# Row work of layers 2 and 3 hung on later tiles, and a fifth buffer for the split adjacency tiles, in a four-layer graph network

### Which function is being tuned?

```python
def _L2_gnn_ref(x, adj, weight):
    adj_hat = adj + jnp.eye(n, dtype=adj.dtype)
    d_inv_sqrt = (jnp.sum(adj_hat, axis=1) + 1e-08) ** (-0.5)
    support = d_inv_sqrt[:, None] * adj_hat * d_inv_sqrt[None, :]
    return jax.nn.relu(jnp.matmul(jnp.matmul(support, x), weight))

def _L3_gnn_ref(x, adj, embed, layer, embed_bias, layer_bias):
    def log_map_zero(y): n = _norm(y); return jnp.arctanh(jnp.clip(n, 0.0, MAX_TANH)) * y / n
    def exp_map_zero(v): n = _norm(v); return jnp.tanh(n) * v / n
    def h_add(x, y):     # a Moebius sum: scalars per row from x.y, |x|^2, |y|^2
        ...
    def h_mul(x, W): return exp_map_zero(log_map_zero(x) @ W)
    h = h_add(h_mul(x, embed), embed_bias[None, :])
    neigh = exp_map_zero(adj @ log_map_zero(h))
    out = h_mul(jnp.concatenate((x, neigh), axis=1), layer)
    return h_add(out, layer_bias[None, :])

h = jnp.maximum(_layernorm(x, axis=-1), 0.0); x = x + _L0_gnn_ref(h, adj, ...)
h = jnp.maximum(_layernorm(x, axis=-1), 0.0); x = x + _L1_gnn_ref(h, ..., adj, ...)
h = jnp.maximum(_layernorm(x, axis=-1), 0.0); x = x + _L2_gnn_ref(h, adj, ...)
h = jnp.maximum(_layernorm(x, axis=-1), 0.0); x = x + _L3_gnn_ref(h, adj, ...)
```

### Which lines change?

The constants that say on which tile the row work hangs are written out, and nearly all are larger. ScalarE's squares in front of the turn, and those of hv in both layers, stand at other offsets. hi and lo have five buffers in place of four for layers 2 and 3; a placeholder of three tiles' room in SBUF is gone. The last quarters of blocks 0 and 1 of layer 3 are worked on in alternation in place of one after the other. On GpSimd the root of the next block's layer norm goes ahead of the second logarithm map of the block.

```diff
+DEEP = 5
...
-TURNS += grouped(2, of_blocks(2, range(2), range(QUARTERS - 1))) + grouped(2, of_blocks(2, range(2), [QUARTERS - 1]))
+TURNS += grouped(2, of_blocks(2, range(2), range(QUARTERS - 1))) + [of_blocks(2, range(2), [QUARTERS - 1])]
...
-PACE2, PACE3 = 1.08, 0.98
-LOGS_US, LOG_MAP_US, MIX_US = 1.8, 7.2, 7.8
 TAKE_SUMS, WEIGH = LAG, LAG + 2
-TURN_H, EMBED_H, TAKE_PQ2, DOT2 = 18, 20, 22, 24
-_sq1 = TURN_H * PACE2 + 0.8
-LOGS2 = at_step(_sq1 + LOGS_US, PACE2)
...
-MOBIUS3 = at_step(_sq2 + MIX_US - 0.8, PACE3)
-assert max(LATE2, MOBIUS3) + 4 < POST_STEPS
+TURN_H, EMBED_H, LOGS2, TAKE_PQ2, DOT2, TANH2, MOBIUS2, LOGS2B, LATE2 = 20, 23, 24, 26, 28, 33, 38, 49, 53
+TAKE_PQ3, TANH3, LOGS3, W3, TANH3B, MOBIUS3 = 9, 14, 18, 23, 33, 38
...
-        sb("room", [P, 3, R4, F])
+        hi_more = sb("hi_more", [P, ROWS], F32R)
+        lo_more = sb("lo_more", [P, ROWS], F32R)
...
+        HI = [hi[:, i, :] for i in range(BUFS)] + [hi_more[:, :]]
+        LO = [lo[:, i, :] for i in range(BUFS)] + [lo_more[:, :]]
...
-                a_hi, a_lo = hi[:, n % BUFS, :], lo[:, n % BUFS, :]
+                a_hi, a_lo = HI[n % DEEP], LO[n % DEEP]
...
-                if n < BUFS:
+                if n < DEEP:
                     act.wait_ge(et_used, ESTEPS)
                 else:
-                    act.wait_ge(spent, STEPS + n - BUFS + 1)
-                act.activation(hi[:, n % BUFS, :].rearrange("p (r m) -> p r m", r=R4), src, ACT.Copy)\
+                    act.wait_ge(spent, STEPS + n - DEEP + 1)
+                act.activation(HI[n % DEEP].rearrange("p (r m) -> p r m", r=R4), src, ACT.Copy)\
                    .then_inc(hi_done, 1)
...
             def post2(s, j):
-                if j == TURN_H - 1:
+                if j == TURN_H:
                     act.wait_ge(hw_ready, s + 1)
                     squares(hw, sq1, sq1_ready, 0)
-                if j == TURN_H:
+                if j == TURN_H + 1:
                     squares(hw, sq1, sq1_ready, 1)
-                if j == TURN_H + 1:
+                if j == TURN_H + 2:
                     take_hT(s)
...
-                if j == MOBIUS2 + 3:
+                if j == MOBIUS2 + 6:
                     act.wait_ge(mixed, s + 1)
                     squares(hv, sq3, sq3_ready, 0)
-                if j == MOBIUS2 + 4:
+                if j == MOBIUS2 + 7:
                     squares(hv, sq3, sq3_ready, 1)
...
-                if j == W3 + 3:
+                if j == W3 + 6:
                     act.wait_ge(w_ready, s + 1)
                     squares(hv, sq2, sq2_ready, 0)
-                if j == W3 + 4:
+                if j == W3 + 7:
                     squares(hv, sq2, sq2_ready, 1)
...
-                dve.tensor_tensor(lo[:, n % BUFS, :].rearrange("p (r m) -> p r m", r=R4), src,
-                                  hi[:, n % BUFS, :].bitcast(F32).rearrange("p (r m) -> p r m", r=R4), ALU.subtract)\
+                dve.tensor_tensor(LO[n % DEEP].rearrange("p (r m) -> p r m", r=R4), src,
+                                  HI[n % DEEP].bitcast(F32).rearrange("p (r m) -> p r m", r=R4), ALU.subtract)\
                    .then_inc(lo_done, 1)
...
             def post2(s):
-                root(3, s)
                 pool.wait_ge(sq1_ready, s + 1)
                 ch = Chain(s * PER2)
                 log_map(ch, sc0[:, :], sq1[:, :], s * 2 + 1)
                 mix(ch, sq2[:, :], y2[:, 0:1], sc0[:, :], s + 1, s + 1, s + 1)
+                if s < BLOCKS - 1:
+                    root(3, s + 1)
                 pool.wait_ge(sq3_ready, s + 1)
                 log_map(ch, sc1[:, :], sq3[:, :], s * 2 + 2, s_ready, s + 1)
...
             pool.wait_ge(y2_done, 2)
+            root(3, 0)
             for s in range(0, BLOCKS):
                 post2(s)
```

More of the change, by code:

```diff
@@ L12 @@
 import itertools
-import math
 from contextlib import ExitStack
@@ L107 @@
 POST_STEPS = 2 * TILES
-def at_step(us, pace):
-    return math.ceil(us / pace)
-PACE2, PACE3 = 1.08, 0.98
-LOGS_US, LOG_MAP_US, MIX_US = 1.8, 7.2, 7.8
 TAKE_SUMS, WEIGH = LAG, LAG + 2
-TURN_H, EMBED_H, TAKE_PQ2, DOT2 = 18, 20, 22, 24
-_sq1 = TURN_H * PACE2 + 0.8
-LOGS2 = at_step(_sq1 + LOGS_US, PACE2)
[L121 to L132, removed]
-MOBIUS3 = at_step(_sq2 + MIX_US - 0.8, PACE3)
-assert max(LATE2, MOBIUS3) + 4 < POST_STEPS
+TURN_H, EMBED_H, LOGS2, TAKE_PQ2, DOT2, TANH2, MOBIUS2, LOGS2B, LATE2 = 20, 23, 24, 26, 28, 33, 38, 49, 53
+TAKE_PQ3, TANH3, LOGS3, W3, TANH3B, MOBIUS3 = 9, 14, 18, 23, 33, 38
 GROUPS = TILES // R4
```

### What did one profiled run look like?

One profiled execution on the slowest core, in us unless ns is written; L12 is line 12 of the kernel. 1 busy time (PEld: TensorE's weight loads), 2 busy tenths in 40 slices (PEclk: granted clock), 3 DMA queues, 4 the chain that ended last, 5 costly groups with the idle time before them and its releaser, 6 DMA issues.

```text
span 1482.5 us, 22886 instructions
## 1 busy us (share of the span) xinstructions
PE 1305.4 (88%) x8326; PEld 1106.2 (75%) x8326; DVE 1173.0 (79%) x1993; ACT 1062.3 (72%) x1916; POOL 387.8 (26%) x887
## 2 busy tenths in 40 slices
PE   5377998999948998899899899999999999999991
PEld 3266776888837988898888888777778777778881
DVE  3879996688779999999999477777777776777772
ACT  3457777676758998999898566767666667777762
POOL 0001002000000101101110103655555543565445
PEclk9678998999978999999999999999999999999996
DMA  9999975888844444444444547464755556657530
GB/s 328 401 368 364 345 279 202 312 324 320 335 185 171 171 171 171 157 170 158 149 165 171 227 171 283 154 249 166 279 204 200 206 197 250 250 234 281 217 113 14
DMA packets 80144, 337.66 MB, mean 228 GB/s; under 512 B 3616, under 2 KB 12960, under 8 KB 73376
## 3 DMA queue, kind: packets, MB, share of 16 engines
q1 hardware_dynamic: 68752, 315.11, 56.4%
q10 hardware_dynamic: 11280, 21.11, 3.8%
HBM read 313.13 MB, written 23.07 MB: 227 GB/s over the span
## 4 chain that ended last, share of the span: by engine, by line
PE 39%; DVE 33%; POOL 13%; DMA 5%; ACT 4%; issue 4%; SPq 3%; POOLq 0%; ACTq 0%
PE TP L554 6%; PE TP L642 6%; POOL ps L1409 6%; DVE ring L1296 5%; DVE ring L1286 5%; PE OT L576 4%; DVE R L1292 4%; PE OT L578 4%; DMA ring<-in_adj_dram 4%; PE OT L577 4%; PE OT L665 3%; PE OT L666 3%; PE OT L667 3%; DVE e_beside L1296 3%; DVE e_beside L1286 2%
## 5 line engine op out<-in xcount | busy, mean ns | idle before, releaser
L1134 DVE TENSOR_TENSOR lo<-TP,hi 128x512 fp32r<-128x512 f32 x352 | 240.1, 688 | 104.1 <-ACT hi L851 102.8
L703 PE MATMUL OT<-H,ET 128*128 128x128 f32 x2048 | 286.6, 284 | 39.0 <-ACT ET L962 37.7
L703 PEld LDWEIGHTS OT<-H,ET 128*128 128x128 f32 x2048 | 253.1, 195 | 62.9 <-ACT ET L962 59.0
L851 ACT ACTIVATE hi<-TP 128x512 fp32r<-128x512 f32 x352 | 207.6, 594 | 124.7 <-PE TP L554 123.0
L1087 DVE TENSOR_TENSOR lo<-TP,hi 128x512 fp32r<-128x512 f32 x256 | 172.8, 687 | 68.1 <-ACT hi L781 65.5
L781 ACT ACTIVATE hi<-TP 128x512 fp32r<-128x512 f32 x256 | 151.9, 597 | 104.1 <-PE TP L642 94.6
L554 PE MATMUL TP<-idf,ring 128*128 128x128 f32 x1408 | 210.9, 272 | 0.0
L554 PEld LDWEIGHTS TP<-idf,ring 128*128 128x128 f32 x1408 | 175.3, 140 | 46.3 <-issue 0.2
L642 PE MATMUL TP<-idf,ring 128*128 128x128 f32 x1024 | 160.8, 282 | 21.7 <-DMA ring<-in_adj_dram 21.7
L642 PEld LDWEIGHTS TP<-idf,ring 128*128 128x128 f32 x1024 | 133.7, 146 | 60.6 <-DMA ring<-in_adj_dram 17.3
L962 ACT ACTIVATE ET<-TP 128x512 f32<-128x512 f32 x256 | 144.0, 633 | 12.7 <-PE TP L688 12.5
(11 more groups left out here) (181 smaller groups left out, 2703.1 us busy)
## 6 DMA issues: line engine op xcount, KB each, us to landing
ring<-in_adj_dram SPq DMA_DIRECT2D x124, 2048.0 KB, 8.7
ring<-at_scratch SPq DMA_DIRECT2D x20, 2048.0 KB, 8.1
at_scratch<-ring ACTq DMA_DIRECT2D x20, 1024.0 KB, 7.6
ring<-in_adj_dram SPq DMA_DIRECT2D x4, 1024.0 KB, 8.5
H<-in_L_gnn_inlayer_dram SPq DMA_DIRECT2D x2, 1024.0 KB, 7.9
e_beside<-in_L_gnn_inlayer_dram SPq DMA_DIRECT2D x2, 1024.0 KB, 12.8
out_dram<-X SPq DMA_DIRECT2D x8, 256.0 KB, 7.2
W<-in_L_gnn_W_dram ACTq DMA_DIRECT2D x1, 128.0 KB, 4.1
```

The costliest lines, as they stand in the source:

```text
L703: mm = pe.matmul(OT[i // R4][:, r * P:(r + 1) * P], ET[:, g % BUFS, k, :], H[:, g * R4 + k, :], start=(g == 0 and k == 0), stop=(g == GROU ...
L851: act.activation(hi[:, n % BUFS, :].rearrange("p (r m) -> p r m", r=R4), src, ACT.Copy)\
L1134: dve.tensor_tensor(lo[:, n % BUFS, :].rearrange("p (r m) -> p r m", r=R4), src, hi[:, n % BUFS, :].bitcast(F32).rearrange("p (r m) -> p r ...
```

### What were the times without the change?

| | |
|---|---|
| time, median of 3 runs | 1485.85 us (1483.5 to 1486.87) |
| the profiled execution's own time | 1484.3 us |
| its span in the trace | 1482.5 us |
| TensorE matmul busy | 1305.4 us, 88% |
| VectorE busy | 1173.0 us, 79% |
| ScalarE busy | 1062.3 us, 72% |
| GpSimd busy | 387.8 us, 26% |
| DMA | 337.66 MB, 228 GB/s over the span |

### Did it help?

Change in run time: -0.18%.

The kernel after takes 1482.18 us (median of 20 runs, 1479.51 to 1484.89) against 1484.79 us for the kernel before beside it (20 runs): a ratio of 0.9982, 95% interval 0.9975 to 0.9989. That is 2.6 us, or 0.18%, faster. The profiled execution has a span of 1481.2 us.

The account below looks back on a forecast made before the run. The prediction took TensorE's 21.3 us of idle time in layers 2 and 3 to bound the gain. From 1485.85 us it subtracted 11 us won and added 4 us for a longer end: 1479 us, range 1472 to 1488.

Parts of the forecast that it names:

- TensorE sets the pace, and its idle 21.3 us bound the gain: Layers 2 and 3, 860 to 1440 us: TensorE busy 558.68 of 580 us; idle 12.4 and 8.9 us bounds the gain.
- Waits of ScalarE, VectorE and TensorE in layer 2 make the idle time, and later tiles take them away: Layer 2 row work: ScalarE waits 15.8 and 9.7 us, VectorE 9.1, TensorE 5.4; these should nearly vanish.
- three tiles later: Row work: the squares and turn of hw hang three tiles later, so waits should nearly vanish in layer 2.
- 11 of the 21.3 us are won: Passes of layers 2 and 3: 11 us of TensorE's 21.3 us idle time won, the larger part in layer 2.
- VectorE's wait for be: VectorE stands 9.1 us for GpSimd's be; among the waits that should nearly vanish in layer 2.
- The Möbius step beside the next block's scaling eats some of it: Layer 2 on VectorE: the step falls beside the next block's scaling and adding, a burst eating some gain; no separate size.
- The fifth buffer does little: Buffers for hi and lo: little effect, since a natural tile still waits for its transposes in four PSUM buffers.
- The end gets 4 us longer, through the seven tiles: End of layer 3: alternation delays block 0 seven tiles, carried to block 6's mix on GpSimd; block 7 starts 4 us later.
- the 7.1 us foreseen: Block 6's second mix on GpSimd, layer 3: start moves from 1443.50 to about 1450.6, after the last tiles.

### Why the direction of the prediction was right and its size was not

The prediction said 1479 us, 6.9 us faster, with 0.68 for faster by over 0.2% and 0.16 for within 0.2%. The kernel became 2.6 us faster, 0.18%, inside the range given (1472 to 1488) and just inside the bounds of "within 0.2%", not the outcome it held likeliest. Two terms were mis-sized, both the same way: the time won in the tiles was 7.9 us and not 11, and the end grew by 5.0 us and not 4. The larger miss is the first: it expected a smaller part of the gain in layer 3, and behind tile 288 time was lost.

**The main cause.** Two large pieces nearly cancel. The row work of layer 2 stopped holding up TensorE: from tile 0 to tile 288 the kernel takes 332.73 us where it took 342.02, 9.3 us less. The end behind the last tile grew from 30.91 to 35.95 us, 5.0 us more, and tiles 288 to 511 of layer 3 take 1.4 us more. With the layer 2 part alone (its nine tile numbers, the offsets of its squares and the moved root) in the kernel before, the time fell by 6.7 us (ratio 0.9956, 0.9941 to 0.9972) and the end kept its 31.0 us. With the two last quarters of layer 3's blocks 0 and 1 put back one after the other in the kernel after, the end went back to 31.98 us.

In what follows hw is a block's layer-norm output, which ScalarE squares and TensorE turns, hv the result of its Möbius step, be and sc scalars per row from GpSimd, and rs the root in the layer norm.

**"TensorE sets the pace, and its idle 21.3 us bound the gain": not exceeded, but not a bound that the traces bear out.** It idled for 12.4 and 8.9 us in the two stretches from 860 to 1440 us, and no variant won more than 9.7 us by tile 304. But the time won is not all idle time. From tile 0 to tile 288, before and after, with the stretch, its time, and the busy time of PE, PEld, DVE, ACT and POOL, the granted clock, the DMA share and GB/s:

```profile
856.17:1198.19 342.02, 326.87 (x1856) 265.07 (x1857) 256.18 (x558) 230.57 (x551) 166.02 (x441) 1.00 0.55 210
```

```profile
857.69:1190.42 332.73, 322.24 (x1856) 265.90 (x1857) 252.58 (x558) 226.07 (x549) 169.36 (x429) 1.00 0.56 216
```

The idle part fell from 15.2 to 10.5 us, 4.7 of the 9.3; the other 4.6 us went from time that the profile counts as busy, with 1856 matmul records in both. The ends of matmuls are modelled in the profile, so here its idle time did not measure what could be won.

**"Waits of ScalarE, VectorE and TensorE in layer 2 make the idle time, and later tiles take them away": right in kind, with the wrong owner for one wait.** The prediction hung the gain on squares and turn "three tiles later" (the squares of hw moved three, the turn two, from 18 to 20) and named the moved root beside them. ScalarE's wait for hw was in the end one for GpSimd. The timeline of the kernel before, at block 5 of layer 2, counted from 0:

```profile
1094.91 0.20 POOL L1409 TENSOR_TENSOR sc<-ps 128x4 f32<-128x4 f32 x1
1095.19 1.62 POOL L1365 TENSOR_TENSOR rs<-ve,nhalf 128x4 f32<-128x4 f32 x1
1096.85 0.60 DVE L1040 TENSOR_SCALAR yw<-X,mv,rs 128x128 f32<-128x128 f32 x2
...
1099.68 0.42 DVE L1050 TENSOR_SCALAR hw<-yw 128x512 f32<-128x512 f32 x1
1100.13 0.31 ACT L860 ACTIVATE sink<-hw 128x128 bf16<-128x128 f32 x1 [2.90 <-DVE hw L1050]
1100.15 0.42 PEld L602 LDWEIGHTS PP<-idf,hw 128*128 128x128 f32 x4 [1.51 <-DVE hw L1050]
```

Read it backwards from TensorE's idle 1.51 us: hw is late because the scaling is late, that because rs is late, and rs starts at 1095.19, the moment GpSimd has written the last sc of the block before. The same places in the kernel after:

```profile
1090.07 1.34 POOL L1346 TENSOR_TENSOR rs<-ve,nhalf 128x4 f32<-128x4 f32 x1 [7.54 <-DVE ve L1015]
```

```profile
1093.86 0.41 DVE L1031 TENSOR_SCALAR hw<-yw 128x512 f32<-128x512 f32 x1
```

```profile
1097.10 0.30 ACT L841 ACTIVATE sink<-hw 128x128 bf16<-128x128 f32 x1
```

The root has its input at 1089.93 and starts at 1090.07, and hw is finished at 1094.27, 2.8 us before ScalarE takes it. With the turn and squares back on their early tiles, but the root still moved and the other late tiles kept, ScalarE's wait for hw stayed at 0.3 us where it had been 16.7 over the same stretch; its wait for hv came back, 13.4 us, and 3.0 of the 6.5 us won up to tile 256 were lost (4.8 of 5.6 up to tile 511, of which some 1.5 are a lower granted clock near tile 308). That kernel took 1481.05 us, 3.0 below the kernel before beside it. With the later tiles but the root in its old place the kernel took 1533.99 us, since VectorE then waited 7 us a block for rs. So the two parts are one change: the second logarithm map was put so late that it would have held up the next block's root. What the moved root is worth on the old tiles was not run.

**"11 of the 21.3 us are won": 7.9 us are.** 9.3 in the tiles up to 288, where the row work of layer 2 lies, as foreseen for the larger part; behind them nothing, but 1.4 us lost. Layer 3's later tile numbers hardly move its tiles: with the old numbers put back, tiles 288 to 511 took 252.43 us against 252.07. The loss goes with the alternation of the last quarters. Tiles 328 to 511 hold the same products and weightings in every variant. They took 206.0, 205.9 and 205.4 us in the three traces with the alternation (the kernel after, the one with four buffers, the one with layer 3's old numbers). In the five without it (the kernel before, the kernel after without the alternation, and the three with the layer 2 part alone) they took 203.9 to 204.4 us. Tiles 288 to 328 together took 46.4 us before and 46.0 after, so the loss lies behind them. Taking the alternation out of the kernel after, with no other edit, won 2.1 us there. Part of that can be the lower granted clock near tile 344, which two of the three have; the third, with 205.4 us, has none there. Which row work, moved by seven tiles, stands in TensorE's way was not traced. VectorE's wait for be, counted on as well, stayed and grew (9.1 to 11.8 us).

**"The Möbius step beside the next block's scaling eats some of it": not settled.** TensorE's waits for lo in layer 2 grew from 6.2 us (871 to 1160 us before) to 9.1 us (872.6 to 1156 us after), which fits; no run took that burst apart.

**"The fifth buffer does little": right.** Taking it away left the ratio at 0.9982. Its trace is 1.9 us longer over both layers, and 1.6 of that lie in two places where the clock granted to that execution was 0.50; a kernel with five buffers was as slow there. No more than 0.3 us is left for the buffer.

**"The end gets 4 us longer, through the seven tiles": right in mechanism, 5.0 us in size.** The first operation of block 7 on GpSimd moved from 6.05 to 9.90 us behind the last tile, 3.85 us, because block 6's mix, started behind the last tile, was still running. It starts 7.6 us later against the last product (5.34 us ahead before, 2.26 behind after), near the 7.1 us foreseen. With the alternation taken out the end is 31.98 us and block 7 starts at 6.06 us again, so the seven tiles carry 4.0 of the 5.0 us. The other 1.2 us between block 7's start and the end came from a place the prediction did not look at. They do not need the seven tiles: without the alternation the end is still 1.1 us above the old, and block 7's first three operations on GpSimd take 1.41, 0.44 and 1.44 us. VectorE's last four operations of block 6 now run beside block 7's first on GpSimd, as the timeline of the kernel after shows:

```profile
1452.39 1.54 POOL L1390 TENSOR_TENSOR nth<-sq,half 128x4 f32<-128x4 f32 x1
1452.95 0.69 DVE L1197 TENSOR_TENSOR tw<-lB,be 128x512 f32<-128x512 f32 x1
1453.67 0.69 DVE L1201 TENSOR_TENSOR yw<-yw,tw 128x512 f32<-128x512 f32 x1
1454.02 0.44 POOL L1394 TENSOR_SCALAR nth<-nth 128x4 f32<-128x4 f32 x1
1454.40 0.69 DVE L1231 TENSOR_TENSOR X<-yw,X 128x512 f32<-128x512 f32 x1
1454.55 1.44 POOL L1390 TENSOR_TENSOR ps<-nth,mone 128x4 f32<-128x4 f32 x1
```

In the kernel before the same three of GpSimd took 1.04, 0.23 and 1.04 us with VectorE idle: 1.1 us less. No run took the overlap alone away, so its part is read from the traces. The Trainium skill, "SBUF — State Buffer", section "Who interferes with whom", says that a VectorE instruction with two SBUF inputs contends with a GpSimd instruction that reads SBUF, since both read through a shared interface. These rows agree: the two tensor-tensor additions and the product beside them have two SBUF inputs each.

**What the alternation is for.** The prediction priced it only as a cost. It delays the tile that first wants the features of layer 2's last block from 308 to 312. Without it TensorE stood still 2.01 us at tile 308 and lost 4.0 us around it, for layer 2's last step now hangs on tiles 309 to 311. The alternation saves that, costs 2.1 us in tiles 328 to 511 and 4.0 us at the end. Up to tile 511 it saves 2.9 us (584.80 against 587.73), of which 1.1 lie in tiles 288 to 304, where the trace without it has the lower clock and the other has not; with the quarters one after the other the kernel took 1478.56 us (ratio 0.9956, 0.9944 to 0.9969), 3.6 us less than the kernel after. So on the later tiles of layer 2 the alternation did not pay.

### What carries over to other kernels?

When row work is moved to later tiles, follow the last block of the last layer through it by hand. In the middle of the pass the delay is covered, but behind the last tile it is paid in full, here 5.0 of 7.9 us. Read a wait back to the engine that was busy when it began: ScalarE's wait for VectorE was a root queued behind a logarithm map on GpSimd. On the later tiles, putting that one instruction back cost 55 us (1533.99 against 1478.48), putting the squares and the turn back 2.6 us (1481.05). Two traces of a pipelined pass are best compared tile by tile from its first tile, since the lead-in differs by more than the effect; and before a difference of 1 us between two stretches is read as the effect of an edit, look at the clock that each was granted.

### What did the runs show of the hardware?

- Small GpSimd operations on 128x4 slow down by 38 to 91% while VectorE runs operations with two SBUF inputs: 1.04 to 1.54 us, 0.23 to 0.44 us and 1.04 to 1.44 us at the end of the kernel after.
- The same idle time of TensorE was followed by either of the clock's two levels. Behind 2.01 us of idle time at tile 308 the granted clock was 0.50 (1.2 GHz) in the kernel after without the alternation and 1.00 (2.4 GHz) in the one with the layer 2 part alone; tiles 304 to 328 took 30.5 and 28.8 us, and 26.5 without the wait.
- The first product of layer 2 stood at 856.17, 857.69, 853.77, 852.09, 853.82, 853.00, 857.07 and 853.65 us in the eight profiled executions (the kernel before, the one after, and the six variants), though the instructions ahead of it are the same in all. That spread of 5.6 us is twice the effect measured, and why it arises was not tried. The medians of the runs with four buffers, with layer 3's old numbers, without the alternation and with the early squares lie 1.7 to 2.7 us below what their traces give from the first tile on, which may come from the same part.
